# Turned attention heads by identity products on TensorE, with probabilities normalised in PSUM

## The chip, the cores and the metric

One core of one Trainium2 chip runs the whole program. The metric is the device time of one execution in microseconds (us), lower is better. The engines are TensorE (PE; its weight loads are listed as PEld), VectorE (DVE), ScalarE (ACT), GpSimd (POOL) and SyncE (SP), which issues most of the DMA.

## The reference

An audio tower of one layer on 64 rows of 5000 genes. A masked weight maps each row to 16 tokens of 128 features; attention runs over the 16 tokens of each row; a mixture of 64 experts (two per token, plus a shared one) follows. Cut to what matters:

```python
h = einsum('bg,egp->bep', x, weight * mask) + bias              # 64 rows x 16 tokens x 128
h = h + attention(layernorm(h))                                   # 8 heads of 16 (+2 turned by rope), causal over 16 tokens
h = h + experts(layernorm(h))                                     # top 2 of 64 experts, + shared expert
# in attention:
scores = where(causal, q . k * scale, lowest)
attn = softmax(scores, axis=-1)
out = einsum('bhqk,bhkd->bhqd', attn, v)                          # weighed values, summed over the keys
return (out.transpose(0, 2, 1, 3).reshape(b, s, d)) @ W_o.T
```

## The kernel before, in words

**Tiling.** A chunk holds two tokens of all 64 rows, so 128 partitions (64 rows of token 2j, 64 of token 2j+1) and 8 chunks (`NCH`). Chunk j attends over n = 2j+2 keys, which all lie within its partitions: `kcat` and `vcat` hold the keys and values of all tokens so far, along the free dimension. So attention itself is elementwise work of DVE: multiply keys by the query (L1257, L1258), sum over the head's elements into PSUM (`raw`, L1266), subtract the maximum (L1278, L1279), exponential on ACT (`probs`, L640), then `weigh_values`: sum of the probabilities (L1287), values times probabilities into `prod` (L1288), reciprocal (L1292), and `sum_heads`: sum over the keys into PSUM (L1296) and division by the sum (L1297) into `o`.

**The loop.** Pass c of 8 runs the gene sums of chunk c (`sum_genes`, L841: 40 MB of weights stream through `ring`, masked by DVE and POOL, summed by PE), the projections and scores of chunk c-2, and the output side of chunk c-3. On PE a pass begins, for c of 5, 6 and 7, with `spin` (L926: products of the identity with itself, which nothing reads), then `turn_o` (L900: one transposition of `o`), `turn_xn` (L859), `attend` (L904: times W_o), `project` (L863), gene sums, `turn_xf` (L908), `turn_qk` (L867), `gate` (L912), `qkv` (L873 to L884), `rank_tokens` (L918, L920), `values` (L892), gene sums. ACT copies results out of PSUM, among them `heads_k` (L629 into `kcat`) and `heads_v` (L634 into `vcat`). On DVE the chunk's weighing is the last step of a pass; mask pieces (L1236), `add_attended` (L1323), `choose` and `place` stand between the others. The ranks of a token's experts give its slots; POOL scatters the normed rows to DRAM by slot (L485).

**After the loop** the order of each engine is written out by hand. The chunks are j = 5, k = 6, l = 7. Experts run in 12 groups: load of scattered rows (L398), `turn_xs` (L984; L988 in the second round, groups 8 to 11), `up` (L1010), `silu` (ACT L702), `mid` (POOL L507 or DVE L1406), `turn_mid` (L1024), `down` (L1040), `copy_y` (ACT L712), store (L404). Chunk 7's rows are not scattered: DVE marks their slots (`mark_slots`, L1356) and PE adds them by a product (`add_last`, L994). Last come the shared expert, the gather (L532) and the output. The attention steps of chunks 5, 6 and 7 stand between the first groups. The rows of chunks 0 to 4 belong to the first round, those of chunks 5 and 6 to the second.

**Waits.** Every engine runs its instructions in the order written; semaphores join them, one for each kind of result (`s_o`: heads ready, `s_oT`: heads turned, `s_p`: probabilities, `s_kv`: two counts a chunk, keys then values, `s_pmask`: POOL's mask pieces).

Of the kernel before, what the change touches and what calls it, by code (L numbers as in the profile page):

```python
# [19 lines left out]
ALU = mybir.AluOpType  # L20
# [32 lines left out]
SPINS = {5: 5, 6: 10, 7: 14}  # L53
# [117 lines left out]
def tower_kernel(nc, x, tok_w, tok_b, tok_mask, W_dq, W_uq, W_qr, W_dkv, W_ukv, W_kr, W_o,  # L171
                 q_ln_g, q_ln_b, kv_ln_g, kv_ln_b, gate_w, w1, w3, w2, sw1, sw3, sw2, consts, masks, out):
    with ExitStack() as ctx:
# [46 lines left out]
        vcat = sb("vcat", [P, D, S])  # L220
# [4 lines left out]
        o = sb("o", [P, D])  # L225
# [27 lines left out]

        hm = [mask[:, 256 * i:256 * (i + 1)].rearrange("p (i h) -> p i h", h=H) for i in range(2)]
# [24 lines left out]
        def o_raw(j):  # L279
            return bank[A_BANK(j)][:, P:P + D]  # L280
# [269 lines left out]
        def _(act):  # L550
# [81 lines left out]
            def heads_v(j):  # L632
                act.wait_ge(s_v, j + 1)
                act.copy(vcat[:, :, 2 * j:2 * j + 2].rearrange("p f a -> p a f"),  # L634
                         bank[3][:, 0:2 * D].rearrange("p (a f) -> p a f", a=2)).then_inc(s_kv, 1)
# [180 lines left out]
        def _(pe):  # L816
# [79 lines left out]
            def turn_o(j):  # L896
                pe.wait_ge(s_o, j + 1)
                if 1 <= j < NCH - 2:
                    pe.wait_ge(s_slot, j)
                pe.transpose(bank[A_BANK(j)][:, 0:P], o[:], ident).then_inc(s_oT, 1)  # L900
# [277 lines left out]
        def _(dve):  # L1178
# [70 lines left out]
            def multiply_keys(j):  # L1249
                n, f = 2 * j + 2, NH * DK  # L1250
                dve.wait_ge(s_kv, 2 * j + 2 if j < DIRECT else 2 * j + 1)
                keys, pr = kcat[:, 0:n], prod[:, 0:n * f].rearrange("p (s h d) -> p s h d", h=NH, d=DK)
                if j < DIRECT:
                    main, turned = query, query_rope
                else:
                    main, turned = qcat[:, :, 0:DH], qcat[:, :, DH:DK]
                mark(dve.tensor_tensor(pr[:, :, :, 0:DH], keys[:, :, :, 0:DH], over_keys(main, n), ALU.mult))  # L1257
                dve.tensor_tensor(pr[:, :, :, DH:DK], keys[:, :, :, DH:DK], over_keys(turned, n), ALU.mult).then_inc(s_prod, 1)  # L1258
# [24 lines left out]
            def weigh_values(j):  # L1283
                n = 2 * j + 2
                dve.wait_ge(s_p, j + 1)
                dve.wait_ge(s_kv, 2 * j + 2)
                mark(dve.tensor_reduce(mx[:, 1, :], raw(j).rearrange("p (h s) -> p h s", h=NH), AX.X, ALU.add))  # L1287
                then(dve.tensor_tensor(prod[:, 0:n * D].rearrange("p (h d s) -> p h d s", d=DH, s=n),  # L1288
                                       vcat[:, :, 0:n].rearrange("p (h d) s -> p h d s", d=DH),
                                       raw(j).rearrange("p (h a s) -> p h a s", h=NH, a=1).to_broadcast([P, NH, DH, n]),  # L1290
                                       ALU.mult))
                mark(dve.reciprocal(mx[:, 2, :], mx[:, 1, :]))  # L1292

            def sum_heads(j):
                n = 2 * j + 2
                then(dve.tensor_reduce(o_raw(j), prod[:, 0:n * D].rearrange("p (f s) -> p f s", f=D), AX.X, ALU.add))  # L1296
                dve.tensor_tensor(o[:].rearrange("p (h d) -> p h d", d=DH), o_raw(j).rearrange("p (h d) -> p h d", d=DH),  # L1297
                                  mx[:, 2, :].rearrange("p (h a) -> p h a", a=1).to_broadcast([P, NH, DH]), ALU.mult).then_inc(s_o, 1)

            def heads(j):  # L1300
                weigh_values(j)
                sum_heads(j)
# [58 lines left out]
            for c in range(NCH):  # L1361
# [27 lines left out]
                if b >= 0 and c < NCH - 1:  # L1389
                    heads(b)  # L1390
# [41 lines left out]
            sum_heads(j)  # L1432
# [5 lines left out]
            sum_heads(k)  # L1438
# [7 lines left out]
            sum_heads(l)  # L1446
# [103 lines left out]
```

## Time and profile before

| | |
|---|---|
| median of 3 runs | 243.69 us (243.01 to 244.26) |
| profiled execution, its own time | 242.65 us |
| its span, first to last instruction | 240.9 us |
| PE busy | 186.2 us (77%) |
| DVE busy | 152.3 us (63%) |
| POOL busy | 146.0 us (61%) |
| ACT busy | 82.6 us (34%) |
| DMA | 65.12 MB, mean 270 GB/s |
| mean granted TensorE clock | 0.96 of full speed |

Busy shares are averages over the span. The weights stream in until about 125 us at some 420 GB/s, the expert weights until about 160 us; the loop over the chunks ends near 154 us, the last attention steps near 200 us, and the rest is experts, gather and output. A row of the timeline gives start, duration, engine, line, operation, output and inputs, count, and in brackets the idle time of the engine before it with what ended that.

### The profile page before, as it was taken

How to read it: one execution, taken by the hardware profiler on the slowest of the kernel's cores; microseconds unless marked ns; L12 is line 12 of the kernel's file. 1: busy time of each engine (PE TensorE's matmuls, PEld its weight loads, DVE VectorE, ACT ScalarE, POOL GpSimd, SP SyncE). 2: the span in 40 equal slices, each digit the busy share in tenths (PEclk: the TensorE clock that was granted, in tenths of full speed). 3: DMA queues.
4: the chain of work that ended last, by engine and by line, in shares of the span. 5: the costliest groups of instructions: out<-in, count | busy, mean ns of one | idle time of the engine just before them, and what ended most of it. 6: DMA issues, size and time to landing. Idle time of an engine off the chain costs nothing.

```text
span 240.9 us, 6285 instructions
## 1 busy us (share of the span) xinstructions
PE 186.2 (77%) x2583; PEld 157.0 (65%) x2583; DVE 152.3 (63%) x366; ACT 82.6 (34%) x245; POOL 146.0 (61%) x117
## 2 busy tenths in 40 slices
PE   0037967458989979899899799977997987999710
PEld 0046956356878967778689688866776776668400
DVE  0014394696487797997988964997799627401391
ACT  2005200003334334151151134244878743345500
POOL 3316579619997959999979958500161641276360
PEclk9999999977999999999999979999999999999975
DMA  6989999999999999999999899949901329133341
GB/s 235 278 321 421 368 417 369 363 420 412 421 416 420 421 419 421 410 424 419 416 375 222 194 217 186 149 87 286 277 5 46 110 72 297 51 101 97 104 100 46
DMA packets 32982, 65.12 MB, mean 270 GB/s; under 512 B 2874, under 2 KB 25367, under 8 KB 32375
## 3 DMA queue, kind: packets, MB, share of 16 engines
q1 hardware_dynamic: 31416, 59.47, 74.5%
q10 hardware_dynamic: 576, 3.26, 3.3%
q0 software_dynamic: 960, 1.97, 3.3%
q8 instruction: 21, 0.34, 0.6%
q14 instruction: 9, 0.07, 0.1%
HBM read 56.96 MB, written 7.73 MB: 269 GB/s over the span
## 4 chain that ended last, share of the span: by engine, by line
PE 31%; DVE 21%; DMA 19%; SPq 9%; POOL 6%; issue 6%; ACT 4%; POOLq 1%; ACTq 0%; DVEq 0%
PE bank L841 12%; DMA ring<-in_L_tok_weight_dram 9%; SPq L361 5%; DMA expert_inputs<-xf,slot_index 4%; DMA ring<-expert_inputs 4%; DVE ring L1236 4%; DVE bank L1266 3%; PE bank L1040 3%; DVE prod L1257 3%; PE bank L1010 3%; DVE prod L1288 2%; DVE bank L1296 2%; POOL ring L465 2%; PE bank L988 2%; PE bank L994 2%
## 5 line engine op out<-in xcount | busy, mean ns | idle before, releaser
L465 POOL TENSOR_TENSOR ring<-ring,mask 128x896 f32<-128x896 f32 (+1 forms) x48 | 92.0, 1943 | 18.8 <-DMA ring<-in_L_tok_weight_dram 18.8
L841 PE MATMUL bank<-ring,xT 128*64 128x128 f32 x1248 | 82.0, 290 | 10.0 <-DVE ring L1236 7.1
L841 PEld LDWEIGHTS bank<-ring,xT 128*64 128x64 f32 x1248 | 74.8, 147 | 14.3 <-DVE ring L1236 8.7
L1236 DVE TENSOR_TENSOR ring<-ring,bank 128x1024 f32<-128x1024 f32 (+1 forms) x45 | 45.7, 1048 | 34.6 <-DMA ring<-in_L_tok_weight_dram 34.4
L454 POOL TENSOR_TENSOR rstd<-mv,half 128x1 f32<-128x1 f32 (+1 forms) x24 | 14.3, 602 | 32.2 <-DVE mv L1244 19.7
L532 POOL DMA_INDIRECT ring<-expert_outputs,slot_index x16 | 16.1, 1004 | 17.2 <-DMA expert_outputs<-ring 12.9
L822 PE MATMUL bank<-cst,w 64*128 64x64 f32 x39 | 5.3, 328 | 16.3 <-DMA w<-in_x_dram 15.7
L485 POOL DMA_INDIRECT expert_inputs<-xf,slot_index x14 | 14.3, 1021 | 4.1 <-issue 3.4
L507 POOL TENSOR_TENSOR mask<-ring,mask 128x256 f32<-128x256 f32 x8 | 7.5, 939 | 15.0 <-ACT ring L702 12.0
L822 PEld LDWEIGHTS bank<-cst,w 64*128 64x128 f32 x39 | 5.0, 220 | 16.5 <-issue 15.7
L926 PE MATMUL bank<-cst 128*128 128x128 f32 x104 | 13.4, 278 | 0.0
L1010 PE MATMUL bank<-w,ring 128*64 128x128 f32 (+1 forms) x256 | 12.9, 277 | 0.5 <-ACT ring L702 0.4
L578 ACT ACTIVATE offset<-shift,rstd 128x1 f32<-128x1 f32 x16 | 4.7, 292 | 24.4 <-POOL rstd L454 24.4
L1040 PE MATMUL bank<-w2p,ring 64*64 64x128 f32 (+1 forms) x256 | 12.8, 273 | 0.3 <-ACT ring L712 0.2
L926 PEld LDWEIGHTS bank<-cst 128*128 128x128 f32 x104 | 12.4, 192 | 0.5 <-issue 0.5
L1266 DVE TENSOR_REDUCE bank<-prod 128x16 f32<-128x288 f32 (+7 forms) x8 | 12.1, 1511 | 0.3
L1010 PEld LDWEIGHTS bank<-w,ring 128*64 128x64 f32 (+1 forms) x256 | 10.2, 123 | 2.5 <-ACT ring L693 1.1
L1040 PEld LDWEIGHTS bank<-w2p,ring 64*64 64x64 f32 (+1 forms) x256 | 10.2, 120 | 2.3 <-issue 1.2
L1288 DVE TENSOR_TENSOR prod<-vcat,bank 128x256 f32<-128x256 f32 (+7 forms) x8 | 10.7, 1342 | 0.0
L1296 DVE TENSOR_REDUCE bank<-prod 128x128 f32<-128x256 f32 (+7 forms) x8 | 10.6, 1322 | 0.0
L712 ACT COPY ring<-bank 128x512 f32<-128x512 f32 x12 | 7.0, 585 | 8.5 <-PE bank L1040 8.5
L1257 DVE TENSOR_TENSOR prod<-kcat,bank 128x256 f32<-128x256 f32 (+5 forms) x6 | 6.5, 1089 | 5.2 <-ACT vcat L634 5.2
(153 smaller groups left out, 291.0 us busy)
## 6 DMA issues: line engine op xcount, KB each, us to landing
ring<-in_L_tok_weight_dram SPq DMA_DIRECT2D x48, 832.0 KB, 12.9
expert_inputs<-w ACTq DMA_DIRECT2D x3, 1024.0 KB, 10.0
ring<-expert_inputs SPq DMA_DIRECT2D x6, 512.0 KB, 6.1
expert_outputs<-ring SPq DMA_DIRECT2D x12, 256.0 KB, 2.5
mask<-in_L_tok_mask_dram SPq DMA_DIRECT2D x3, 832.0 KB, 16.4
w<-in_x_dram SPq DMA_DIRECT2D x1, 1250.0 KB, 13.8
w2p<-in_L_ffn_w_dram SPq DMA_DIRECT2D x1, 1024.0 KB, 19.6
xT<-masks_dram SPq DMA_DIRECT2D x1, 1024.0 KB, 8.8
```

Source lines behind the costliest of these rows:

```text
L454: pool.tensor_tensor(rstd[:, a:b], mv[:, a:b, 1], half[:, 0:b - a], ALU.pow).then_inc(s_rstd, 1)
L465: pool.tensor_tensor(unit(j, q, SPLIT(q // 2), UC), unit(j, q, SPLIT(q // 2), UC), mask[:, (m + SPLIT(q // 2)) * D:(m + UC) * D], ALU.mult ...
L485: pool.indirect_dma_start(out=xs_dram[j // NCH1], out_offset=bass.IndirectOffsetOnAxis(ap=s_idx[:, j, k:k + 1], axis=0), in_=xf[:, j, :], ...
L532: pool.indirect_dma_start(out=yg[:, 2 * j + k, :], out_offset=None, in_=ys_dram[r], in_offset=bass.IndirectOffsetOnAxis(ap=s_idx[:, j, k:k ...
L841: last = pe.matmul(bank[0][64 * par:64 * par + 64, 0:D], xT[:, (UC * t + c) * B:(UC * t + c + 1) * B], unit(j, 2 * t + par, c, c + 1), sta ...
L926: pe.matmul(bank[where][:, 256:256 + P], ident, ident, start=True, stop=True)
L1010: last = pe.matmul(bank[U_BANK(g)][row:row + slots, tile * P:(tile + 1) * P], xsT[g % 2][:, n * slots:(n + 1) * slots], w13[:, EXPERT(g, n ...
L1040: last = pe.matmul(bank[Y_BANK(g)][row:row + slots, tile * D:(tile + 1) * D], hT[g % 2][H * par:H * par + H, tile * H + col:tile * H + col ...
L1236: dve.tensor_tensor(both(j, t, a, b), both(j, t, a, b), m.rearrange("p (u f) -> p u f", u=1).to_broadcast([P, 2, (b - a) * D]), ALU.mult). ...
L1266: then(dve.tensor_reduce(raw(j).rearrange("p (h s) -> p s h", h=NH), prod[:, 0:n * f].rearrange("p (s h d) -> p s h d", h=NH, d=DK), AX.X, ...
L1288: then(dve.tensor_tensor(prod[:, 0:n * D].rearrange("p (h d s) -> p h d s", d=DH, s=n), vcat[:, :, 0:n].rearrange("p (h d) s -> p h d s", ...
L1296: then(dve.tensor_reduce(o_raw(j), prod[:, 0:n * D].rearrange("p (f s) -> p f s", f=D), AX.X, ALU.add))
```

## The change

The heads are no longer summed over the keys by DVE. DVE waits for the reciprocal of the probabilities' sum, multiplies the probabilities by it in PSUM, and writes the weighed values per key into `prod` (for chunks 5 to 7 into `weighed`, a part of the mask tile that is free by then). PE adds these n tiles of 128x128 by products with the identity that accumulate in PSUM; the result is the turned heads, where one transposition of `o` stood. `vcat` changes its layout from features by keys to keys by features, so that ACT's copy and the weighing walk it in order. The spins fall from 5, 10, 14 to 2, 5, 8. Waits are added: the key products (`multiply_keys`) wait for the products of an earlier chunk, the weighing of chunk 5 for POOL's last mask piece, and that of chunks 6 and 7 for the products of the chunk before. `sum_heads` and `o` go.

```diff
--- before.py
+++ after.py
@@ -50,7 +50,8 @@
 WREM = 16
 LEAD = 3
 STORED_FIRST = 4
-SPINS = {5: 5, 6: 10, 7: 14}
+IN_LOOP = NCH - 3
+SPINS = {5: 2, 6: 5, 7: 8}
 SCATTERED = {4: (0,), 5: (1,), 6: (2,), 7: (3,)}
 
 HELD = 4
@@ -217,12 +218,11 @@
         cqT = sb("cqT", [P, P])
         ckvT = sb("ckvT", [P, P])
         kcat = sb("kcat", [P, S, NH, DK])
-        vcat = sb("vcat", [P, D, S])
+        vcat = sb("vcat", [P, S, D])
         qcat = sb("qcat", [P, NH, DK])
         prod = sb("prod", [P, S * NH * DK])
         sc = sb("sc", [P, S * NH])
         mx = sb("mx", [P, 3, NH])
-        o = sb("o", [P, D])
         top = sb("top", [P, NCH, 8])
         topi = sb("topi", [P, NCH, 8], U32)
         ew = sb("ew", [P, 3, NCH, 2])
@@ -251,6 +251,7 @@
         fin = ring_view(17280, NCH * D).rearrange("p (j d) -> p j d", d=D)
         ssil, shs = ring_view(18304, 512), ring_view(18816, 512)
 
+        weighed = mask[:, 1024:1024 + S * D]
         hm = [mask[:, 256 * i:256 * (i + 1)].rearrange("p (i h) -> p i h", h=H) for i in range(2)]
         gt = [mask[:, 512 + 256 * i:768 + 256 * i].rearrange("p (i h) -> p i h", h=H) for i in range(2)]
         slot_iota, hot = xT[:, 0:M_SLOTS], prod[:, 0:M_SLOTS]
@@ -276,8 +277,9 @@
         def raw(j):
             return bank[A_BANK(j)][:, 0:(2 * j + 2) * NH]
 
-        def o_raw(j):
-            return bank[A_BANK(j)][:, P:P + D]
+        def by_keys(j):
+
+            return prod if j < IN_LOOP else weighed
         more = [bank[1][:, 0:2 * D], bank[1][:, 2 * D:4 * D], bank[4][:]]
         query = bank[3][:, C_QKV:C_QKV + D].rearrange("p (h d) -> p h d", d=DH)
         query_rope = bank[3][:, C_QKV + D:C_QKV + D + RD].rearrange("p (r h) -> p h r", r=R)
@@ -631,7 +633,7 @@
 
             def heads_v(j):
                 act.wait_ge(s_v, j + 1)
-                act.copy(vcat[:, :, 2 * j:2 * j + 2].rearrange("p f a -> p a f"),
+                act.copy(vcat[:, 2 * j:2 * j + 2, :],
                          bank[3][:, 0:2 * D].rearrange("p (a f) -> p a f", a=2)).then_inc(s_kv, 1)
 
             def probs(j):
@@ -897,7 +899,11 @@
                 pe.wait_ge(s_o, j + 1)
                 if 1 <= j < NCH - 2:
                     pe.wait_ge(s_slot, j)
-                pe.transpose(bank[A_BANK(j)][:, 0:P], o[:], ident).then_inc(s_oT, 1)
+                src = by_keys(j)
+                for s in range(2 * j + 2):
+                    last = pe.matmul(bank[A_BANK(j)][:, 0:P], src[:, s * D:(s + 1) * D], ident,
+                                     start=s == 0, stop=s == 2 * j + 1)
+                last.then_inc(s_oT, 1)
 
             def attend(j):
                 pe.wait_ge(s_oTs, j + 1)
@@ -1249,6 +1255,8 @@
             def multiply_keys(j):
                 n, f = 2 * j + 2, NH * DK
                 dve.wait_ge(s_kv, 2 * j + 2 if j < DIRECT else 2 * j + 1)
+                if j >= 1:
+                    dve.wait_ge(s_oT, min(j, IN_LOOP))
                 keys, pr = kcat[:, 0:n], prod[:, 0:n * f].rearrange("p (s h d) -> p s h d", h=NH, d=DK)
                 if j < DIRECT:
                     main, turned = query, query_rope
@@ -1284,22 +1292,18 @@
                 n = 2 * j + 2
                 dve.wait_ge(s_p, j + 1)
                 dve.wait_ge(s_kv, 2 * j + 2)
-                mark(dve.tensor_reduce(mx[:, 1, :], raw(j).rearrange("p (h s) -> p h s", h=NH), AX.X, ALU.add))
-                then(dve.tensor_tensor(prod[:, 0:n * D].rearrange("p (h d s) -> p h d s", d=DH, s=n),
-                                       vcat[:, :, 0:n].rearrange("p (h d) s -> p h d s", d=DH),
-                                       raw(j).rearrange("p (h a s) -> p h a s", h=NH, a=1).to_broadcast([P, NH, DH, n]),
-                                       ALU.mult))
-                mark(dve.reciprocal(mx[:, 2, :], mx[:, 1, :]))
-
-            def sum_heads(j):
-                n = 2 * j + 2
-                then(dve.tensor_reduce(o_raw(j), prod[:, 0:n * D].rearrange("p (f s) -> p f s", f=D), AX.X, ALU.add))
-                dve.tensor_tensor(o[:].rearrange("p (h d) -> p h d", d=DH), o_raw(j).rearrange("p (h d) -> p h d", d=DH),
-                                  mx[:, 2, :].rearrange("p (h a) -> p h a", a=1).to_broadcast([P, NH, DH]), ALU.mult).then_inc(s_o, 1)
-
-            def heads(j):
-                weigh_values(j)
-                sum_heads(j)
+                sv = raw(j).rearrange("p (h s) -> p h s", h=NH)
+                then(dve.tensor_reduce(mx[:, 1, :], sv, AX.X, ALU.add))
+                then(dve.reciprocal(mx[:, 2, :], mx[:, 1, :]))
+                then(dve.tensor_tensor(sv, sv, mx[:, 2, :].rearrange("p (h a) -> p h a", a=1).to_broadcast([P, NH, n]), ALU.mult))
+                if j == IN_LOOP:
+                    dve.wait_ge(s_pmask, UNITS * NCH)
+                if j > IN_LOOP:
+                    dve.wait_ge(s_oT, j)
+                dve.tensor_tensor(by_keys(j)[:, 0:n * D].rearrange("p (s h d) -> p s h d", h=NH, d=DH),
+                                  vcat[:, 0:n, :].rearrange("p s (h d) -> p s h d", d=DH),
+                                  raw(j).rearrange("p (h s a) -> p s h a", h=NH, a=1).to_broadcast([P, n, NH, DH]),
+                                  ALU.mult).then_inc(s_o, 1)
 
             def stats_h(j):
                 dve.wait_ge(s_hres, j + 1)
@@ -1387,7 +1391,7 @@
                     less_max(b)
                 mask_pieces(VECTOR_SHARE[3])
                 if b >= 0 and c < NCH - 1:
-                    heads(b)
+                    weigh_values(b)
             def shared_mid(i):
                 dve.wait_ge(s_ssil, i + 1)
                 if i == 1:
@@ -1429,13 +1433,11 @@
             weigh_values(j)
             stats_h(l)
             weights(0, NCH1)
-            sum_heads(j)
             multiply_keys(k)
             sum_scores(k)
             less_max(k)
             add_attended(j)
             weigh_values(k)
-            sum_heads(k)
             choose(j)
             multiply_keys(l)
             sum_scores(l)
@@ -1443,7 +1445,6 @@
             add_attended(k)
             weigh_values(l)
             place(j)
-            sum_heads(l)
             choose(k)
             place(k)
             add_attended(l)
```

## Rows read from the trace of the kernel before

**Rows 1.** The page, part 1: busy time, share of the span, instructions.

```profile
PE 186.2 (77%) x2583; PEld 157.0 (65%) x2583; DVE 152.3 (63%) x366; ACT 82.6 (34%) x245; POOL 146.0 (61%) x117
```

**Rows 2.** The view by windows: stretch; each engine's busy time; granted clock; DMA share; GB/s.

```profile
165.20:174.30 9.10, 8.60 (x93) 7.27 (x93) 6.00 (x13) 6.73 (x19) 1.21 (x2) 1.00 1.12 292
174.30:192.10 17.80, 15.74 (x252) 12.79 (x251) 15.24 (x37) 14.06 (x37) 8.65 (x9) 1.00 0.18 55
192.10:203.00 10.90, 8.53 (x136) 6.72 (x134) 4.64 (x25) 5.35 (x14) 4.03 (x5) 1.00 0.54 153
203.00:222.60 19.60, 19.60 (x377) 14.81 (x378) 5.82 (x12) 7.65 (x16) 10.10 (x10) 1.00 0.38 103
```

**Rows 3.** The timeline, head of the pass with chunk 3's heads (start, duration, engine).

```profile
120.00 0.33 PE L900 MATMUL bank<-cst,o 128*128 128x128 f32 x1 [1.08 <-DVE o L1297]
...
124.64 0.11 PEld L867 LDWEIGHTS bank<-cst,qkn 128*64 128x64 f32 x1 [0.15 <-ACT qkn L605]
```

**Rows 4.** The timeline, DVE, chunk 3.

```profile
112.44 1.22 DVE L1257 TENSOR_TENSOR prod<-kcat,bank 128x1024 f32<-128x1024 f32 x1 [0.41 <-ACT vcat L634]
...
115.68 0.22 DVE L1279 TENSOR_TENSOR sc<-bank,mx 128x64 f32<-128x64 f32 x1
...
116.95 0.22 DVE L1287 TENSOR_REDUCE mx<-bank 128x8 f32<-128x64 f32 x1
...
117.08 1.21 DVE L1288 TENSOR_TENSOR prod<-vcat,bank 128x1024 f32<-128x1024 f32 x1
...
118.33 0.20 DVE L1292 RECIPROCAL mx<-mx 128x8 f32<-128x8 f32 x1
...
119.66 0.29 DVE L1297 TENSOR_TENSOR o<-bank,mx 128x128 f32<-128x128 f32 x1
```

**Rows 5.** The timeline, PE: spins, and the turning of the second round.

```profile
133.81 3.39 PE L926 MATMUL bank<-cst 128*128 128x128 f32 x28
...
211.80 1.16 PE L988 MATMUL bank<-cst,ring 128*128 128x128 f32 x8
...
212.88 1.08 PE L1010 MATMUL bank<-w,ring 128*32 128x128 f32 x32
```

**Rows 6.** The timeline, ACT: copies of keys and of values, chunk 3.

```profile
110.67 0.38 ACT L629 COPY kcat<-bank 128x256 f32<-128x256 f32 x1
...
111.81 0.60 ACT L634 COPY vcat<-bank 128x256 f32<-128x256 f32 x1 [0.76 <-PE bank L892]
```

**Rows 7.** The timeline: last early scatter, chunk 5's turning, first expert inputs.

```profile
152.65 0.97 POOL L485 DMA_INDIRECT expert_inputs<-xf,slot_index  x1 [0.30 <-issue]
...
160.91 0.33 PE L900 MATMUL bank<-cst,o 128*128 128x128 f32 x1 [0.88 <-DVE o L1297]
...
165.21 0.65 PE L984 MATMUL bank<-cst,ring 128*128 128x128 f32 x4 [1.60 <-DMA ring<-expert_inputs]
```

**Rows 8.** The view by windows, one microsecond.

```profile
160.00:161.00 1.00, 0.12 (x3) 0.09 (x2) 0.96 (x3) 0.89 (x5) 0.00 (x0) 1.00 0.02 8
```

**Rows 9.** The timeline, chunk 6: probabilities, gate, values of chunk 7.

```profile
170.00 0.27 DVE L1287 TENSOR_REDUCE mx<-bank 128x8 f32<-128x112 f32 x1 [2.82 <-ACT bank L640]
...
174.02 0.43 PE L912 MATMUL bank<-gwT,xfT 128*128 128x64 f32 x2
...
175.26 0.42 PEld L892 LDWEIGHTS bank<-wukv,ckvT 85*64 85x64 f32 x8 [0.41 <-ACT kcat L629]
```

**Rows 10.** The timeline, chunk 7 and the start of the second round.

```profile
192.72 0.68 PE L1024 MATMUL bank<-cst,mask 64*64 64x64 f32 x16 [0.30 <-ACT ring L708]
...
196.12 0.59 POOL L454 TENSOR_TENSOR rstd<-mv,half 128x1 f32<-128x1 f32 x1
...
202.97 1.16 PE L988 MATMUL bank<-cst,ring 128*128 128x128 f32 x8 [1.36 <-DMA ring<-expert_inputs]
```

**Rows 11.** The timeline, the last pass's turning.

```profile
138.56 0.33 PE L900 MATMUL bank<-cst,o 128*128 128x128 f32 x1 [1.36 <-DVE o L1297]
```

**Rows 12.** The view by windows, after it.

```profile
140.00:143.00 3.00, 3.00 (x29) 2.90 (x30) 2.25 (x7) 1.78 (x8) 1.70 (x3) 0.50 1.11 218
```

## The prediction, made before the changed kernel was run

> **What bounds the kernel now.** I read the page first. TensorE (PE) is the fullest engine, at 77% of the span; VectorE (DVE) is at 63% [rows 1]. An average doesn't say which wait ends last, so the timeline came next, at three kinds of place.
>
> *The loop over chunks, 50 to 140 us.* At the start of a pass PE runs its idle-filling products with the identity (the spins), then waits for DVE's heads, transposes them, and goes on through projection and the gene sums. It later hands the values to ScalarE (ACT), ACT to DVE, and DVE's scores, softmax and weighing give the next heads. Before the transposition PE stands 1.08 us in the pass with chunk 3 [rows 3]. So a pass is one serial ring, PE, then ACT, then DVE, and what one part gains and another loses is simply added. Just after it PE waits only 0.15 us for ACT's normed projections: a slip of more than that is kept [rows 3].
>
> *Around 160 us* PE waits 1.60 us for the first expert inputs, whose load starts when the scatter issued at 152.65 has landed [rows 7]. At 160 to 161 us the DMA share is 0.02 [rows 8]: transfers queued long before have just drained, so this landing depends little on when the scatter was issued.
>
> *The last two chunks, 165 to 203 us.* PE works in a fixed order that mixes attention with the expert groups. It is busy 8.60 of 9.10, 15.74 of 17.80 and 8.53 of 10.90 us [rows 2], and from 203.0 to 222.6 without a gap [rows 2]. DVE has slack: it waits 2.82 us for the probabilities of chunk 6 [rows 9]. In this stretch PE is the bound.
>
> **The change part by part.**
>
> *One product.* The turned heads were one transposition, 0.33 us until visible [rows 3]. They become 2j+2 accumulating float32 products of 128 by 128 with the identity. An f32 product is two instructions, a transposition one: fourteen spins are a row of x28, four products in the second round's turning are x8, four transpositions are x4 [rows 5, 7]. The fourteen took 3.39 us, so 0.24 each; four products whose stationary tile changes, the form added here, let the next work start after 1.08 us, so 0.27 each [rows 5]. I take 0.24, since the long run is the nearer case, and keep 0.21 to 0.27. There are 2+4+...+16 = 72 products: 17.3 us of PE work, against eight transpositions removed.
>
> The Trainium skill ("FP8 and Floating Point Precision", TensorE Precision Notes) says true float32 takes four passes; the page "TensorE: Matmul & The Clock Gate" (Terms) calls a transpose mode four times faster for float32. Here the trace shows two against one, so the rows decide. By four against one, from the transposition's 0.11 us, a product would be 0.44 us and the end at least 6 us later than I forecast.
>
> *DVE, per chunk.* Removed: the sum over keys and the division of the heads. For chunk 3 the weighing starts at 117.08 and runs 1.21 us to 118.29; the heads are done at 119.66 + 0.29 = 119.95 [rows 4]: 1.66 us go. Added ahead of the weighing: the reciprocal (0.20) now has to be waited for, and a multiplication in PSUM of n*8 elements comes in, like the subtraction of the maximum (0.22) [rows 4]. Chained steps start some 0.04 us after the one before ends, and the weighing now starts about 0.22+0.20+0.22+0.12 = 0.76 us after the sum instead of 0.13 (117.08 - 116.95): +0.64. Net gain 1.0 us for chunk 3; by the same working 0.8 for chunk 2 and 1.25 for chunk 4. The weighing's own operands change layout (probabilities now stepped and repeated within); the row that reads keys with another layout costs 1.22 us for the same 1024 elements, against 1.21 [rows 4], so I cost this at nothing, with up to 0.3 us as the upper end and 0.1 of gain as the lower.
>
> *ACT's value copy* wrote with a step of 16 elements and now writes densely: 0.60 us for 128x256 against 0.38 for the key copy of the same size [rows 6]. The ring gains 0.22 us a pass; the two ends are 0 and 0.25.
>
> *The spins* fall from 5, 10, 14 to 2, 5, 8. They lie inside PE's wait (1.08 us are left after ten spins), and DVE comes only about 0.8 to 1.3 us sooner while the spins removed are 0.7 to 1.4 us long. So cover remains and this is worth nothing in itself.
>
> *Waits added.* Multiplying the keys waits for the products of an earlier chunk, since they share `prod`; those run at the head of the same pass, long before. Queued behind it on DVE are the score sum and mask pieces, nobody pays. Chunk 5's weighing waits for GpSimd's last mask multiplication, over before DVE gets there; the last two wait for the products of the chunk before, which on my times end some 4 us earlier. Cost 0, at most 0.5 us.
>
> **The sum, in order of time.** In the loop n products show 0.24n+0.16 us after they start, against 0.33. Early passes have slack (ACT's DMA issues, DVE's order). Chunk 2: +1.27 PE, -0.8 DVE, -0.22 ACT = +0.25, taken by PE's small waits behind it, such as the 0.15 us [rows 3]. Chunk 3: +1.75 -1.0 -0.22 = +0.5, of which some 0.25 goes the same way. Chunk 4: +2.23 -1.25 -0.22 = +0.75. The loop ends 1.0 us later.
>
> Chunk 5: twelve products, 2.9 us, where PE had 0.88 us waiting for the heads and 1.60 waiting for expert inputs [rows 7]. So 0.3 is left, and the first turning of expert inputs moves from 165.2 to 166.5: +1.3.
>
> Chunk 6: DVE gains 2 us here, and it is worth nothing: the next key product waits for ACT's keys in any case, and the turning sits on PE behind the gate product of 174.02 [rows 9]. Fourteen products, 3.36 us, end at 177.7 where the values started at 175.26 [rows 9]: +2.4. From there ACT's copies, its table load and chunk 7's probabilities follow PE with almost no gap; I give back 0.2. Total +3.5.
>
> Chunk 7: sixteen products, 3.84 us, +3.7 over the transposition. PE had 0.30 waiting for ACT, and the normed chunk came back late because GpSimd was still issuing the scatter (its reciprocal root started at 196.12); these give back 1.5 [rows 10]. PE came to the second round at 202.97-1.36 = 201.6; it now comes at 201.6+3.5+2.2 = 207.3, while its data moves from 202.97 to 206.5 and PE's wait of 1.36 us disappears [rows 10]. +4.3 at 203 us. After that PE has no gaps and nothing changes [rows 2].
>
> On the profiled execution (span 240.9, time 242.65 us) the sum gives 245.2 and 246.95. The median of the runs is 243.69, 1.04 above that execution, so the time I forecast is **248.0 us**.
>
> A second look by occupancy alone: from 165.2 to 203.0 PE idles 0.50+2.06+2.37 = 4.93 us [rows 2], and thirty products less two transpositions are 7.0. Filling every gap leaves +2.1, or 245.8.
>
> **The rivals.**
>
> *Cheap products.* If an accumulating product with the identity cost no more than a transposition (four let PE go on in 0.65 us, some 0.11 each [rows 7]), the loop would gain 0.8 us (lost at the landing near 161), chunk 6 cost 0.5, chunk 7 nothing: **244.2 us**, no slowdown; with the half-clock stretch gone too, 243. It decides from about 0.14 us a product downwards. Against it: both rows of f32 products with the identity [rows 5]. The skill's page "TensorE: Matmul & The Clock Gate" (Back-to-back issue gap) gives about 81 ns for a product of 128 columns in a stream, by which this would be the result; no f32 row here agrees.
>
> *Gaps fill.* PE's many short waits are taken up whole and the half-clock stretch after 140 us goes as well, the products keeping PE busy there: **245.8 us**, the occupancy figure. For it: the second look. Against it: PE and ACT feed each other in turn, so a late PE makes a late ACT.
>
> *The clock falls more.* In the last pass, after 1.36 us of waiting [rows 11], the granted clock reads 0.50 from 140 to 143 us, that is 1.2 in place of 2.4 GHz [rows 12]. With fewer spins the wait there grows to about 1.6 us. One more such stretch, or ten products at the lower level, costs 1.5 to 2.5 us: **250.5 us**.
>
> **How the numbers follow.** Forecast 0.52, gaps fill 0.18, clock falls more 0.17, cheap products 0.13. No range under about 245 would cover the unknown product price (0.21: -1.4 us), the copy and the weighing (-0.5 to +1.5 us), or more slack; above, the clock and 0.27 a product (+1.4) reach 251.2. The range is 244.9 to 251.2 us. About 0.5% (1.2 us) is what a measurement of this kernel can tell from no change. Slower by more 0.86: nearly all but cheap products. Within 0.08, faster 0.06: both from cheap products, the latter with the better clock, and from slack I don't see.
>
> **What would show it.** The products' rows: 144 instructions at the turning's line, 0.12 us apart. DVE's heads done 0.8 to 1.3 us sooner after the values; value copy 0.38 us. PE's wait before the turning about as long as now. First expert inputs turned at 166 to 167 us, values of chunk 7 near 179, the second round's turning near 207 with no DMA wait ahead of it. If it begins at 203 again, or the loop's passes are shorter than now, I am wrong; likewise if the products come 0.06 us apart.

## The result and the profile after

| | before | after |
|---|---|---|
| median of 10 runs on the same chips | 243.34 us (241.39 to 249.13) | 246.42 us (244.87 to 247.28) |
| profiled execution, its own time | 242.65 us | 246.49 us |
| its span | 240.9 us | 244.7 us |

The ratio of the times is 1.0123 (95% interval 1.0087 to 1.0158): the change costs 3.0 us. The profiled executions lie 3.84 us apart. Some kernels have a few executions that are more than 1.5% above their fastest; the ratios leave these out and the medians hold all, so a ratio is not quite that of the two medians beside it.

The page of the changed kernel, parts 1, 4 and 5 (busy time by engine; the chain of waits by engine; groups with count, busy time, mean ns):

```profile
PE 197.8 (81%) x2691; PEld 170.2 (70%) x2691; DVE 145.3 (59%) x358; ACT 81.2 (33%) x245; POOL 146.8 (60%) x117
...
PE 53%; DVE 14%; DMA 11%; SPq 9%; ACT 5%; issue 4%; POOL 1%; POOLq 1%; ACTq 0%; DVEq 0%
...
L904 PE MATMUL bank<-cst,prod 128*128 128x128 f32 x60 | 8.0, 284 | 3.2 <-DVE prod L1303 3.2
...
L904 PE MATMUL bank<-cst,mask 128*128 128x128 f32 x84 | 10.1, 278 | 0.0
```

VectorE lost 7.0 us of work and TensorE gained 11.6 [rows 1]. The 72 products are 60 + 84 = 144 instructions, and the 84 of chunks 5 to 7 wait for nobody (0.0): their heads are always ready, TensorE is what is late. PE now holds 53% of the chain, against 31% in the kernel before.

The view by windows of the changed kernel, at the stretches of [rows 2], the later ones shifted by what TensorE is late (stretch; busy time of PE, PEld, DVE, ACT, POOL; granted clock; DMA share; GB/s):

```profile
165.20:174.30 9.10, 8.60 (x95) 7.11 (x93) 4.89 (x13) 6.80 (x19) 1.21 (x2) 1.00 0.84 223
174.30:194.30 20.00, 18.46 (x281) 15.96 (x279) 13.09 (x34) 14.09 (x38) 8.53 (x9) 1.00 0.17 48
194.30:206.40 12.10, 11.78 (x167) 10.22 (x165) 3.35 (x18) 5.03 (x13) 4.00 (x5) 1.00 0.57 163
206.40:226.00 19.60, 19.59 (x379) 14.79 (x378) 7.05 (x18) 8.06 (x17) 10.10 (x10) 1.00 0.32 87
```

TensorE's idle time was 0.50 + 2.06 + 2.37 = 4.93 us between the first expert inputs and the second round [rows 2]; it is now 0.50 + 1.54 + 0.32 = 2.36. Its busy time there rose from 32.87 to 38.84 us. Of these 6.0 us, 2.6 fell into gaps, and the rest, 3.4, is length. Behind that, 19.60 us are as full as before.

The timeline of the changed kernel, TensorE (answers to [rows 3, 7, 9, 10, 11]):

```profile
119.84 2.05 PE L904 MATMUL bank<-cst,prod 128*128 128x128 f32 x16 [0.95 <-DVE prod L1303]
...
138.49 2.50 PE L904 MATMUL bank<-cst,prod 128*128 128x128 f32 x20 [1.21 <-DVE prod L1303]
...
142.01 3.06 PE L843 MATMUL bank<-ring,xT 128*64 128x128 f32 x52
...
160.28 2.94 PE L904 MATMUL bank<-cst,mask 128*128 128x128 f32 x24
...
165.29 0.60 PE L990 MATMUL bank<-cst,ring 128*128 128x128 f32 x4
...
174.51 3.34 PE L904 MATMUL bank<-cst,mask 128*128 128x128 f32 x28
177.78 0.66 PE L894 MATMUL bank<-wukv,ckvT 85*64 85x128 f32 x8
...
194.28 3.84 PE L904 MATMUL bank<-cst,mask 128*128 128x128 f32 x32
...
206.35 1.16 PE L994 MATMUL bank<-cst,ring 128*128 128x128 f32 x8
```

The price of a product reads directly off two rows: fourteen start at 174.51 and the values start at 177.78, 3.27 / 14 = 0.234 us each. The first expert inputs start at 165.29, as in the kernel before (165.21), but with no wait for DMA: TensorE comes later, and the load of these rows, issued at 160.89 us before and at 158.70 now, landed sooner. The 1.60 us of waiting [rows 7] have become products. The second round starts at 206.35 against 202.97, and its wait of 1.36 us [rows 10] is gone too.

The timeline of the changed kernel, VectorE in chunks 3, 6 and 7 (answers to [rows 4, 9]):

```profile
117.81 0.22 DVE L1296 TENSOR_REDUCE mx<-bank 128x8 f32<-128x64 f32 x1
118.06 0.20 DVE L1297 RECIPROCAL mx<-mx 128x8 f32<-128x8 f32 x1
118.30 0.23 DVE L1298 TENSOR_TENSOR bank<-bank,mx 128x64 f32<-128x64 f32 x1
118.57 1.22 DVE L1303 TENSOR_TENSOR prod<-vcat,bank 128x1024 f32<-128x1024 f32 x1
...
170.22 0.27 DVE L1296 TENSOR_REDUCE mx<-bank 128x8 f32<-128x112 f32 x1 [2.66 <-ACT bank L642]
...
174.71 0.23 DVE L1335 MAX8 top<-bank 128x8 f32<-128x64 f32 x1 [1.50 <-PE bank L918]
...
184.55 0.29 DVE L1296 TENSOR_REDUCE mx<-bank 128x8 f32<-128x128 f32 x1 [1.54 <-ACT bank L642]
```

Sum to weighing is 118.57 - 117.81 = 0.76 us, and the weighing takes what it took. In chunks 6 and 7 VectorE waits for ScalarE and TensorE. The first of these waits is old (2.82 before, 2.66 now); the other two (1.50, 1.54) stand where the kernel before had no wait, so VectorE's saved time became waiting.

ScalarE's value copy in the timeline of the changed kernel, which took 0.60 us [rows 6]:

```profile
112.90 0.37 ACT L636 COPY vcat<-bank 128x256 f32<-128x256 f32 x1 [0.76 <-PE bank L894]
```

### The profile page after: what moved, and what is told of

Its sections match the earlier page's. It is cut to its first block, busy times and chain, and to the rows that moved or that the text cites. A ratio compares the mean times of both kernels' runs of the same rounds, so it can differ in the third digit from the quotient of the medians.

```text
span 244.7 us, 6503 instructions
## 1 busy us (share of the span) xinstructions
PE 197.8 (81%) x2691; PEld 170.2 (70%) x2691; DVE 145.3 (59%) x358; ACT 81.2 (33%) x245; POOL 146.8 (60%) x117
## 4 chain that ended last, share of the span: by engine, by line
PE 53%; DVE 14%; DMA 11%; SPq 9%; ACT 5%; issue 4%; POOL 1%; POOLq 1%; ACTq 0%; DVEq 0%
PE bank L843 15%; DMA ring<-in_L_tok_weight_dram 8%; PE bank L904 7%; PE bank L1016 5%; SPq L363 5%; PE bank L1046 4%; DVE bank L1274 3%; PE bank L1030 3%; DVE prod L1265 2%; DVE ring L1242 2%; DVE prod L1303 2%; PE bank L894 2%; PE bank L994 2%; PE bank L1000 2%; PE bank L886 2%
## 5 line engine op out<-in xcount | busy, mean ns | idle before, releaser
L1335 DVE MAX8 top<-bank 128x8 f32<-128x64 f32 x8 | 1.9, 233 | 16.1 <-PE bank L918 16.1
L904 PE MATMUL bank<-cst,prod 128*128 128x128 f32 x60 | 8.0, 284 | 3.2 <-DVE prod L1303 3.2
L932 PE MATMUL bank<-cst 128*128 128x128 f32 x76 | 10.3, 279 | 0.0
L904 PE MATMUL bank<-cst,mask 128*128 128x128 f32 x84 | 10.1, 278 | 0.0
L904 PEld LDWEIGHTS bank<-cst,prod 128*128 128x128 f32 x60 | 7.1, 191 | 4.2 <-DVE prod L1303 4.1
```

The source lines that it names most:

```text
L904: last = pe.matmul(bank[A_BANK(j)][:, 0:P], src[:, s * D:(s + 1) * D], ident, start=s == 0, stop=s == 2 * j + 1)
```

## The experiments

Three marks of the timeline carry every comparison: the rows of gene sums (the x80 run ahead of a turning, and the x68 run of the last pass), the first expert inputs turned (x4), and the second round's first turning (x8). In the profiled executions:

| kernel | chunk 2's pass | chunk 3's | chunk 4's | chunk 5's, to the first expert inputs | from there to the second round |
|---|---|---|---|---|---|
| before | 16.17 | 17.39 | 20.05 | 16.18 (1.60 waiting for DMA) | 37.76 (1.36 for DMA) |
| after | 16.30 | 17.71 | 19.11 | 15.79 | 41.06 |
| products in 0 to 5 only | 16.30 | 17.71 | 19.11 | 15.79 | 37.60 (0.40 for DMA) |
| one product each in 6, 7 | 16.30 | 17.71 | 19.12 | 15.79 | 36.45 |
| products in 6, 7 only, old layout | 16.20 | 17.39 | 18.61 | 14.42 | 41.06 |
| before, shorter spins | 16.18 | 19.98 | 18.59 | 14.53 | 36.45 |
| before, spins filled | 16.18 | 17.39 | 18.59 | 15.75 | 36.39 |
| after, spins filled | 16.30 | 17.71 | 19.11 | 16.24 | 40.86 |

(A pass is the stretch from one such row of gene sums to the next. The four columns are differences between starts of such rows: 95.42, 111.59, 128.98, 149.03, 165.21 in the kernel before; 96.38, 112.68, 130.39, 149.50, 165.29 after. The kernels with `BY_TENSOR` are built from the changed one and keep its added waits.)

**The last two chunks the old way, in the changed kernel.**

```diff
+BY_TENSOR = (0, 1, 2, 3, 4, 5)
+                if j not in BY_TENSOR:
+                    pe.transpose(bank[A_BANK(j)][:, 0:P], o[:], ident).then_inc(s_oT, 1)
+                    return
...
+                                           vcat[:, 0:n, :].rearrange("p s (h d) -> p h d s", d=DH),
```

> The changed kernel, but chunks 6 and 7 turn their heads the old way (VectorE sums over the keys, one transposition); chunks 0 to 5 by identity products. If the thirty products of the last two chunks are what costs (TensorE is full from 165 to 203 us), the 3.0 us go: 243.4 us, ratio to before 0.998 to 1.003. If the slip of the loop's serial ring is what costs, it stays near 245.5 to 246.4 us. Both alike would give 244.5.

Measured: 244.04 us against 244.12, ratio 1.0015 (0.9972 to 1.0059), as expected for the products being the price. The loss is gone with the thirty products of chunks 6 and 7. The stretch to the second round is 37.60 us, although the two weighings here read the values with a step and are slow (below), for which TensorE waits 1.50 us in the timeline of this kernel:

```profile
175.07 0.33 PE L908 MATMUL bank<-cst,o 128*128 128x128 f32 x1 [1.50 <-DVE o L1329]
...
201.80 1.16 PE L1002 MATMUL bank<-cst,ring 128*128 128x128 f32 x8 [0.40 <-DMA ring<-expert_inputs]
```

**The complement: chunks 6 and 7 by products, the others the old way, new layout of the values.**

```diff
+BY_TENSOR = (6, 7)
-SPINS = {5: 2, 6: 5, 7: 8}
+SPINS = {5: 5, 6: 10, 7: 14}
```

> The complement: chunks 0 to 5 the old way with the old spins (only the value layout is new), chunks 6 and 7 by thirty identity products. Full TensorE at the end: 246.0 to 246.8 us, all of the change's loss or a little more. Slip of the loop: 243.4 to 244.2 us.

Measured: 248.49 us, ratio 1.0184 (1.0135 to 1.0232), above the whole change's 1.0123 and outside both expectations. They had left out that the old weighing now reads the new layout with a step of 512 bytes. It settles nothing about the products; the next two runs mend it.

**The value layout alone, in the kernel before.**

```diff
-        vcat = sb("vcat", [P, D, S])
+        vcat = sb("vcat", [P, S, D])
...
-                                       vcat[:, :, 0:n].rearrange("p (h d) s -> p h d s", d=DH),
+                                           vcat[:, 0:n, :].rearrange("p s (h d) -> p h d s", d=DH),
```

> The kernel before with the new layout of the values alone (keys by features; VectorE still sums over the keys). The value copy takes 0.38 us in place of 0.60, passes 5 to 7 are 0.2 us shorter each, the weighing reads with a step and costs the same 1.21 us for 1024 elements. At the end 0 to -0.6 us, which is near what can be told: 242.8 to 243.4. If the stepped read costs more, 0.1 to 0.3 us a pass, nothing is gained.

Measured: 249.38 us, ratio 1.0225 (1.0160 to 1.0289): some 5.5 us slower, where no change or a small gain was expected. The groups by form of this kernel (busy us, mean ns) give the price:

```profile
L1305 DVE TENSOR_TENSOR prod<-vcat,bank 128x2048 f32<-128x2048 f32 x1 | 3.7, 3728 | 0.0
...
L1305 DVE TENSOR_TENSOR prod<-vcat,bank 128x1024 f32<-128x1024 f32 x1 | 2.0, 1975 | 0.0
```

1.98 us stand against 1.21 for the same 1024 elements [rows 4], 3.73 against 2.28 for 2048. The new layout only suits the new order of the weighing. The reverse holds too: in the next run the new order reads the old layout, and 2048 elements take 3.64 us.

**Chunks 6 and 7 by products in the kernel before, with its layout and its spins.**

```diff
+BY_TENSOR = (6, 7)
...
+                dve.tensor_tensor(by_keys(j)[:, 0:n * D].rearrange("p (s h d) -> p s h d", h=NH, d=DH),
+                                  vcat[:, :, 0:n].rearrange("p (h d) s -> p s h d", d=DH),
```

> The kernel before, with chunks 6 and 7 alone turned by thirty identity products, and the old layout of the values everywhere, so that the loop is as it was. The complement of the first run without its layout's cost; only the new weighing of chunks 6 and 7 reads with a step (64 bytes), perhaps 1 us dearer each, in VectorE's slack. If the last two chunks carry the whole loss: 245.9 to 247.2 us, and 40.5 to 41.5 us from the first expert inputs to the second round. If the earlier run's 4.4 us were the products' own, 248 again.

Measured: 245.09 us against 244.46, ratio 1.0045 (1.0016 to 1.0075): the stretch is as expected, the total is less. In the timeline of this kernel:

```profile
163.72 0.60 PE L998 MATMUL bank<-cst,ring 128*128 128x128 f32 x4
...
172.94 3.34 PE L912 MATMUL bank<-cst,mask 128*128 128x128 f32 x28
...
192.71 3.84 PE L912 MATMUL bank<-cst,mask 128*128 128x128 f32 x32
...
204.78 1.16 PE L1002 MATMUL bank<-cst,ring 128*128 128x128 f32 x8
```

204.78 - 163.72 = 41.06 us, the very length of the changed kernel, with everything before it old. The thirty products set the length of this stretch. Why the total came out lower is not shown. The trace gives a hint: this execution reached the first expert inputs at 163.72 with no wait, 1.5 us ahead of the kernel before, so the rest is not a constant.

**One product in place of fourteen and sixteen, in the changed kernel.**

```diff
-                for s in range(2 * j + 2):
+                for s in range(2 * j + 2 if j < NCH - 2 else 1):
```

> The changed kernel with one identity product instead of 14 and 16 for chunks 6 and 7: the sum over the keys is left out there, all else (waits, normalisation in PSUM, no sum on VectorE) stays. 28 products of 0.23 us are 6.5 us of TensorE work. If products on a full TensorE are the price: 243.0 to 243.6 us, so that VectorE's shorter chain is worth nothing at the end. If VectorE's chain still matters there, its 4 us should show: 240 to 242 us. If the products are hidden: 246.4 us.

Measured: 242.59 us, ratio 0.9955 (0.9918 to 0.9992), between the two ranges expected; this kernel leaves most of the sum out, and its result is not the attention's. What decides is the stretch, 36.45 us. The old kernel has 36.45 with shorter spins and 36.39 with filled ones (both below). So with nearly no products and all of VectorE's saving kept, the last two chunks gain nothing over the old way: VectorE's saving is worth 0 there, and 41.06 - 36.45 = 4.6 us are the products alone.

**Four more products with the identity in the last pass, in the kernel before.**

```diff
+                if c == NCH - 1:
+                    spin(4, 3)
```

> The kernel before with four more spins (0.93 us) right after the transposition of the last pass: a pure slip of the loop. If TensorE's wait for the first expert inputs, 1.60 us at 165 us, takes it up: 243.3 us, no change. If a slip of the loop is kept: 244.2 us.

Measured: 244.42 us, ratio 0.9997 (0.9953 to 1.0041). A slip of 0.93 us would be 0.4%; the interval's upper end just takes it in. The point estimate suggests that the landing or the idle time after it absorbs a slip in the loop; the run can't prove it.

**Spins shorter, as the change has them, in the kernel before.**

```diff
-SPINS = {5: 5, 6: 10, 7: 14}
+SPINS = {5: 2, 6: 5, 7: 8}
```

> The kernel before with the changed kernel's spins (2, 5, 8) and nothing else of it: the idle time before the transposition grows to 1.7 to 2.8 us. If idle time brings the half clock, passes 5 to 7 show granted 0.50 more often, each such stretch 1.4 us: 244.5 to 247 us. If the spins are of no use: 243.4 us.

Measured: 244.43 us, ratio 1.0027 (0.9982 to 1.0073): the spins by themselves are worth nothing that can be told. But the profile shows where a stretch at half clock went. Timeline, then windows, of this kernel:

```profile
119.97 0.48 PE L900 MATMUL bank<-cst,o 128*128 128x128 f32 x1 [2.20 <-DVE o L1297]
```

```profile
119.00:127.00 8.00, 6.89 (x58) 6.08 (x58) 6.44 (x12) 2.41 (x10) 6.07 (x5) 0.57 1.03 377
```

The kernel before had it after 140 us [rows 12]; here it begins after a wait of 2.20 us for chunk 3's heads, makes that pass 19.98 us in place of 17.39, and the last pass is clean at 18.59. It is clean although TensorE waits even longer for chunk 4's heads there, 2.71 us: from 140 to 146 us the granted clock is 1.00.

**Spins longer (9, 14, 18), in the kernel before.**

```diff
-SPINS = {5: 5, 6: 10, 7: 14}
+SPINS = {5: 9, 6: 14, 7: 18}
```

> The kernel before with four more spins (0.93 us) in each of passes 5, 6 and 7, where TensorE waited 1.01 to 1.36 us for the heads. If the half-clock stretch of the last pass (140 to 143 us, worth 1.4 us) comes from that idle time, it goes and passes 6 and 7 take 17.4 and 18.4 us in place of 17.4 and 20.05; the end gains 0 to 1.4 us (242.0 to 243.4), less what waits for the expert inputs. If the stretch has another cause it stays, and the time is that of before.

Measured: median 244.72 us (238.94 to 248.77); the six times lie so far apart that the ratio (0.9862, 0.9767 to 0.9956) is left inconclusive. The profiled execution is the longest of the six, 248.77 us, so its trace only shows where stretches at half clock can lie. There is none in the last pass any more. Windows and timeline of this kernel:

```profile
139.00:143.00 4.00, 3.75 (x58) 3.34 (x56) 3.44 (x8) 2.02 (x9) 1.50 (x3) 1.00 1.11 218
165.00:171.00 6.00, 5.82 (x28) 5.50 (x28) 0.81 (x5) 1.81 (x7) 0.76 (x2) 0.50 1.20 276
```

```profile
165.18 1.11 PE L984 MATMUL bank<-cst,ring 128*128 128x128 f32 x4 [2.85 <-DMA ring<-expert_inputs]
```

The last pass is at full clock, but TensorE, early, waits 2.85 us for the first expert inputs, and then runs at half. Two further stretches at 0.50 follow in this execution, from 178 and from 209 us.

**The same with that wait filled: six products more ahead of the first expert inputs.**

```diff
+SPINS = {5: 9, 6: 14, 7: 18}
...
+            spin(6, 7)
```

> The kernel before with four more spins in passes 5 to 7 and six more (1.4 us) ahead of the first expert inputs. Both stretches of idle time are filled; if idle time alone brings the half clock, no stretch at 0.50 between 64 and 175 us and 241.5 to 242.8 us. If filling is of no use beyond chance, 243.3 to 244.2.

Measured: 241.22 us against 244.46, ratio 0.9906 (0.9864 to 0.9947): 2.3 us won, and the added products are the only edit. How they win is only in part shown. From 93 to 175 us the clock is 1.00, but this trace too has a stretch at half clock, from 88 to 92 us, after a wait of 1.71 us in a pass without spins; the expectation had none after 64 us. The stretch to the second round is 36.39 us with no wait for DMA, but with shorter spins and nothing filled it is 36.45, so what is gained there is not shown to come from the filling.

**The same filling in the changed kernel** (spins 5, 9, 13 and two products there).

```diff
-SPINS = {5: 2, 6: 5, 7: 8}
+SPINS = {5: 5, 6: 9, 7: 13}
...
+            spin(2, 7)
```

> The changed kernel with its remaining idle time before the products filled as in the run before it (spins 5, 9, 13 and two more ahead of the first expert inputs). Set beside the filled kernel before (ratio 0.991), this gives the price of the change with idle time filled in both. If the products' 4.7 us between first expert inputs and second round are the price and part of it was hidden by a worse clock of the kernel before: ratio to before 1.007 to 1.013 here, 1.6 to 2.3% above the filled one. If filling helps both alike by 2.3 us: 1.002 to 1.005 here.

Measured: 246.04 us against 242.99, ratio 1.0139 (1.0087 to 1.0192): no gain. With idle time filled on both sides the change costs 1.0139 - 0.9906 = 2.3% of 244, some 5.7 us, rather than 3.0 (the two intervals together: 4.1 to 7.3). The cover that the kernel before offered, in waits and in a lower clock, would make such a difference. It is not shown apart from that: 1.0139 lies within the interval of the change itself, and the two kernels are not filled alike.

**The products in bf16, in the changed kernel.** The weighed values and the identity are bf16, the sum stays float32 in PSUM.

```diff
+        weighed = mask[:, 1024:1024 + S * D // 2].bitcast(BF16)
+            return prod[:, 0:S * D // 2].bitcast(BF16) if j < IN_LOOP else weighed
+                    last = pe.matmul(bank[A_BANK(j)][:, 0:P], src[:, s * D:(s + 1) * D], ident_bf[:],
```

> The changed kernel with weighed values and identity in bf16 for all chunks: one instruction a product, about 0.06 us in place of 0.23. If the products' price is all that speaks against the change: the heads of chunk 7 turn in 1.1 us, the stretch from the first expert inputs to the second round takes 37.0 to 37.6 us (41.06 in the changed kernel, 37.76 before, 36.45 with one product), and the loop's passes shrink by 0.8 to 1.5 us each: 240.5 to 242.5 us, faster than both. If the wait for the first expert inputs binds again, it gives 242.5 to 243.

Measured: 240.68 us against 244.21, ratio 0.9896 (0.9839 to 0.9953), faster than both kernels. The timeline of this kernel:

```profile
162.65 1.11 PE L994 MATMUL bank<-cst,ring 128*128 128x128 f32 x4 [3.77 <-DMA ring<-expert_inputs]
...
173.56 0.94 PE L908 MATMUL bank<-ident_bf,mask 128*128 128x128 bf16 x14
...
191.35 1.07 PE L908 MATMUL bank<-ident_bf,mask 128*128 128x128 bf16 x16
```

Fourteen products are fourteen instructions in 0.94 us. VectorE's weighing costs the same with its output in bf16 (1.22 us for chunk 3), so against the changed kernel the price of the products is what differs. Its pass for chunk 4 takes 144.97 - 127.61 = 17.36 us, 1.2 less than the old way undisturbed: here, with cheap products, the saving of VectorE and ScalarE in the loop is seen. Then it waits 3.77 us for expert inputs, and the windows have the clock at 0.50 from 161 to 167 us, so already within that wait. From the first expert inputs to the second round it takes 38.37 us with this stretch in it, more than the 37.0 to 37.6 expected.

**The same with that wait filled** (twelve products).

```diff
+            spin(12, 7)
```

> The kernel with bf16 products, plus twelve spins (2.8 us) where TensorE waited 3.77 us for the first expert inputs and then ran at 0.50 until 167 us. If that idle time brings the half clock, it stays at 1.00 there and 1.0 to 2.0 us go: 239 to 240 us. If not, 240.7 as without them; if the inputs land early, 12 spins cost up to 1 us.

Measured: 241.07 us against 244.46, ratio 0.9864 (0.9806 to 0.9922). No stretch at half clock is left from 64 to 231 us, and from the first expert inputs (164.47, still after 3.02 us for DMA) to the second round it takes 37.22 us. The intervals of this run and the one before overlap; filling is not shown to add anything here.

## Why the prediction was right, and where it was off

It forecast 248.0 us in 244.9 to 251.2, slower; it is 246.42, slower by 3.0 us. By its steps:

*The product's price.* Forecast 0.24 us, two instructions each; measured 0.234, 144 instructions. The cheap-products rival is out, and by experiment as well: where products really are cheap (bf16, 0.07 us), the slowdown is gone. The kernel is then even 1.0% faster than before, where that rival had set 244.2 us, no change.

*VectorE and ScalarE.* The normalisation ahead of the weighing is 0.76 us as forecast, the weighing 1.22 against 1.21, the value copy 0.37 against the forecast 0.38. The waits added cost nothing: the products' line is waited for by ScalarE's copy of the turned heads alone.

*The loop.* Forecast 0, +0.25 and +0.75 for chunks 2, 3 and 4, together +1.0. Against passes of the old way without a stretch at half clock (16.17, 17.39, and 18.60 as in three other kernels) the new ones take +0.13, +0.32 and +0.51, together +0.96. The ring's arithmetic was right within 0.25 us a pass, and in the sum the errors cancelled. What it missed is that the profiled pass of chunk 4 was not an undisturbed one: 20.05 us, 1.45 of them from the lowered clock [rows 12]. The changed kernel's pass has no such stretch, so it is 0.94 *shorter* than the row that I added to. A loop pass shorter than before was among my signs of being wrong; here it means a disturbed row, not a gain.

*The first expert inputs.* **This is the step that failed.** "Moves from 165.2 to 166.5: +1.3" is measured as +0.08. Two terms of it were off.

The loop's was forecast at +1.0 and is +0.47 at the last run of gene sums: -0.49 from the three passes, and +0.96 that the changed execution was already late at 95 us. That lateness is not the change's. It is 1.19 us at 66 us already (67.19 against 66.00), ahead of the first product of the change at 72.03, and the changed loop reaches that row at 64.96 to 65.35 in three kernels above. From 50 to 64 us the changed kernel's profiled execution was granted 0.63 of the clock, that of the kernel before 0.76.

Chunk 5's was forecast at +0.3 and is 15.79 - 16.18 = -0.39. The wait was cover for 1.60 us only as long as the transfer landed as late as it did in that one execution. Where no transfer is waited for, the old way takes 14.42 and 14.53 us here, the new one 15.79: chunk 5's products cost 1.3 us, less than the cover. My reading that the landing hardly depends on the issue held. In the fourteen traces the last early scatter is issued between 149.33 and 155.95 us, and the load that waits for it to land between 158.29 and 160.89, in no common order: an issue at 149.42 gives 158.32 (bf16), at 152.65 160.89 (before), at 155.95 159.95 (layout alone). The kernel before has the latest landing, together with the one with longer spins. The timelines of SyncE show the load of the kernel before and of the changed one:

```profile
160.89 4.10 SPq L398 DMA_DIRECT2D ring<-expert_inputs  x4
...
158.70 4.09 SPq L400 DMA_DIRECT2D ring<-expert_inputs  x4
```

It is a spread of 2.6 us that I had taken for a fixed date.

*Chunks 6 and 7.* Forecast +2.2 and +0.8 after the first expert inputs (3.5 - 1.3, 4.3 - 3.5); measured +2.44 (values at 177.78 against 175.26, less 0.08) and +0.86 (206.35 against 202.97, less 2.52). This is the heart of the loss, sized within 0.3 us, and three experiments carry it: taken out, the loss goes; alone, it makes the same 41.06 us; with one product each, 36.45. VectorE's 2 us were worth nothing, as forecast. After the second round's start nothing changed until the shared expert (19.51 us against 19.54).

*The gaps-fill rival* had two parts. The one on gaps is wrong: 2.6 of 4.9 us were filled, not all. The one on the clock happened in the profiled execution: no stretch at 0.50 from 64 to 233 us (at the very end, with TensorE idle, every kernel has one). The timed executions agree: their median granted clock was 0.965 for the changed kernel and 0.94 to 0.947 for the kernel before beside the experiments. That the products themselves hold the clock up in the last pass is not settled: the old loop had a clean last pass too, with other spins and once with the same.

*The clock-falls-more rival* is out for the changed kernel. It named a real weakness, though: with shorter spins and no products the profiled execution has the stretch in another pass.

On the profiled executions the sum came to 246.95 us, and 246.49 was measured. The difference of 0.46 is -1.2 for the first expert inputs, +0.3 for chunks 6 and 7, and +0.4 from the shared expert to the end (240.9 - 222.48 against 244.7 - 225.89), which I had at nothing. So near a fit is partly luck: the 1.19 us of a disturbed start stand in this total and in no term of mine. On the medians the forecast is 1.6 too high: 0.35 of it is the reference (243.69 for three runs, 243.34 for ten), and the medians lie 3.08 apart where the profiled executions lie 3.84, which fits the clocks: the kernel before is mostly at a lower clock than in its profiled execution (0.96), the changed one at a higher one (0.965 against 0.949).

Open: the loop part and the last-chunks part measured alone (1.0015 and 1.0045) add up to less than the whole (1.0123). Their intervals allow it, and both carry other layouts, but nothing shows where a remainder would be.

## What to carry to other kernels

Moving a reduction to TensorE pays by who is late in that stage, not by how busy the engines are on average: price it in instructions (float32 takes two each), and put it where TensorE has a wait, not where a written order keeps it full. Before adding to a stage's length, ask whether the profiled stage was itself disturbed, by a lowered clock or by a transfer that landed late; both are cover that one execution shows and the next may not. Compare early rows too: two executions can differ by a microsecond before the change has run at all. Where the numbers allow bf16, the same design turned from 1.2% slower to 1.0% faster here.

## What the hardware showed that I had not expected

*Stepped reads.* VectorE's product of 2048 float32 elements takes 2.28 us with the innermost read dense, 3.73 with a step of 512 bytes, and 3.64 with a step of 64 bytes (products in 6 and 7 only, groups by form):

```profile
L1319 DVE TENSOR_TENSOR mask<-vcat,bank 128x2048 f32<-128x2048 f32 x1 | 3.6, 3642 | 0.0
```

So 1.6 times, and hardly dependent on the step's size. The Trainium skill ("SBUF — State Buffer", Door 1: The DMA port swizzle) tells of 16-byte lines in SBUF, and of a penalty for each access that goes to a new line. The two rows agree with it, both steps being longer than a line. The same paragraph gives PSUM shorter lines still; the weighing's operand in PSUM became stepped with the change and cost 0.01 us (1.22 against 1.21), but each of its elements is used 16 times in a row, so that this doesn't speak against it.

*float32 against bf16.* 0.234 us stand against 0.94 / 14 = 0.067: 3.5 times, though only two instructions stand against one. I had set the Trainium skill's "4 passes" ("FP8 and Floating Point Precision", TensorE Precision Notes) aside by the count of instructions; the ratio of the two prices comes near it. What was wrong to derive from it was only the base: the transposition's 0.11 us is a float32 instruction already, not a pass of bf16.

*Half clock after short waits.* Stretches of 3 to 8 us at 1.2 GHz came with or just after TensorE's waits of 1.36 (before), 1.71 (spins filled), 2.20 (shorter spins), 2.85 (longer spins) and 3.77 us (bf16), in different passes. The length of the wait does not decide it: waits of 1.38 us (products in 6 and 7 only, last pass), 1.88 (longer spins, at 86 us) and 2.71 (shorter spins, last pass) were followed by full clock. What does is open. Filling waits with products that nothing reads brought 2.3 us to the kernel before (0.9906) and nothing that could be told to the changed ones.
